# Batch loop of a paged attention layer: scores issued one more turn before the transposes, eight places for the probabilities, and each reciprocal queued a turn behind the maxima of its own batches

## The chip, the cores and the metric

The kernel runs on one core of one Trainium2 chip. The metric is the device time of one execution in microseconds (us); the median of three runs is 150.04 us. One further execution was profiled; its span is counted from its first to its last instruction.

Engine names in the rows: PE is TensorE's matmul and PEld its weight load, DVE is VectorE, ACT is ScalarE, POOL is GpSimd, SP is SyncE. PEclk is the clock that TensorE was granted, as a share of 2.4 GHz (0.50 is 1.2 GHz). L1108 is line 1108 of the kernel before; in the changed kernel the lines of the TensorE block stand one further down.

## The reference

32 batches of 32 tokens with 256 features go through four residual layers: `x + mix0`, `x + mix1`, `x + attention`, `x + (x W^T + adapter)`. The change lies in the attention layer. For it the following is computed (cut to what matters):

```
q, k, v = projections of x (8 query heads, 4 key heads, 32 features a head), rms norm and rotary turn of q and k
k_blocks, v_blocks <- k, v written at kv_lens + t          # paged cache, block_tables gives the pages
scores = einsum('bghtd,bgsd->bghts', q, k_all) * SCALE
allowed = (kpos <= pos) & (kpos > pos - 128)               # only a window of 128 keys
p = softmax(where(allowed, scores, -inf))
o = einsum('bghts,bgsd->bghtd', p, v_all)
x = x + o @ Wo.T
```

So of each batch only the 11 blocks (176 keys, `NKEY`) that its window can touch are read.

## The kernel before

Five engine programs are written out by hand, and counting semaphores tie them together. Each engine works through its own queue strictly as written. The first half (to about 72 us) reads indices, gathers weights and cache blocks, computes the first two layers and q, k and v, and lays out the keys of every batch in `KT`. The change begins at the batch loop that follows.

The loop has 18 turns, `u` = 0 to 17, of two batches each. On one batch the following is done, each step by its engine:

- **scores(b)**, PE, L1091: the scores of 2 groups of heads, 8 matmuls in the profile, into two of the four banks `S_BANK`. The banks of batch b are those of batch b-2, so it waits for the maxima of b-2 (`v_max`).
- **largest(b)**, DVE, L873: adds the mask, takes the row minimum (the scores carry a minus sign) and writes the masked scores to place `b % NP` of `P` in SBUF (named kz in the rows, since `P` lies in the buffer of the cleared keys, as do the values of the last eight batches, `last_values`). Two instructions, one a group.
- **the exponential**, ACT, L646: in place, with the row sum into `rsum`. Two instructions, each with the read of its accumulator.
- **normalise(b)**, DVE, L845: the reciprocal `rinv` of the row sums.
- **the scaling**, POOL, L499: multiplies `P` by `rinv`, in place. Two instructions (`g_norm`).
- **turn_probs(u)**, PE, L1108: transposes the probabilities of batches 2u and 2u+1 into the two banks `wide`, 16 transposes.
- **pt_out(u)**, ACT, L631: copies them to SBUF (`PT`, 88 x 1024).
- **weigh(b)**, PE, L1120: values times probabilities into bank 6, 16 matmuls in the profile for a batch.
- **heads_out(n)**, ACT, L637: copies the result of four batches (tile n) from bank 6 to `oT`.

For every two tiles there follow `project` (PE, L1136), `add_attention` (DVE, L852), `adapter_in` (PE, L1144), `pick_adapter` (DVE, L859), `adapter_out` (PE, L1154 and L1156) and `last_out` (DVE, L866), and SP stores the tile. Of four turns of the loop from u = 6 on, the first holds a `project`, the second an `adapter_in`, and the third and the fourth an `adapter_out` each.

In turn u before the change, PE issues scores(2u), scores(2u+1), the extra step of the turn if there is one, turn_probs(u-1), weigh(2u-4), weigh(2u-3). ACT issues the exponentials of 2u and 2u+1, pt_out(u-1) and, in odd turns, heads_out. DVE issues largest(2u), normalise(2u-1), largest(2u+1), normalise(2u) and then the turn's extra step. Turn 0 also has `new_values(5)` (PE, L1055) and the two halves of `add_new_values(5)` (DVE, L829), which write the last new values into the gathered cache rows. turn_probs(0) waits for both halves, and SP sends those rows to DRAM and reads them back for weigh.

The text speaks of a turn by its turn_probs: T(k) is turn_probs(k), which stands in turn k+1 of the loop before and after the change.

Of the kernel before, what the change touches and what calls it, by code (L numbers as in the profile page):

```python
# [6 lines left out]
B, T, D = 32, 32, 256  # L7
# [75 lines left out]
def build(nc, x, index_rows, fside, table, w0, w1, wqkvT_in, woT_in, norm_scales, kblocks, vblocks, w3T_in,  # L83
# [11 lines left out]
    with ctx:  # L95
# [92 lines left out]
        ang = vflat[:, 4864:5120].rearrange("p (n i) -> p n i", n=2 * NT)  # L188


        NP = 6
        masks = sb("masks", [128, B, NKEY], bf16)
        P = early[:, 0:NP * 2 * NKEY].rearrange("p (k g c) -> p k g c", k=NP, g=2)
        last_values = early[:, NP * 2 * NKEY:NP * 2 * NKEY + BLK * 128]
# [309 lines left out]
        def _(act):  # L504
# [133 lines left out]
                                     bank[O_BANK][:, 0:256].rearrange("p (b h t) -> p b h t", b=BT, h=2),  # L638
                                     ACT.Copy).then_inc(a_ot, 1)

            for u in range(B // 2 + 2):
                for b in (2 * u, 2 * u + 1):
                    if b < B:
                        act.wait_ge(v_max, 2 * b + 2)
                        for g in range(2):
                            nc.scalar.activation(P[:, b % NP, g, :], P[:, b % NP, g, :],  # L646
                                                 ACT.Exp, bias=nmax[:, b, g:g + 1], scale=-1.0,
                                                 accum_out=rsum[:, b, g:g + 1]).then_inc(a_exp, 1)
                if 1 <= u < B // 2 + 1:
                    pt_out(u - 1)  # L650
                if u >= 3 and u % 2 == 1:
                    heads_out((u - 3) // 2)
# [3 lines left out]
        def _(dve):  # L656
# [46 lines left out]
            for h in range(2):  # L703
                b = slice(B // 2 * h, B // 2 * h + B // 2)
# [86 lines left out]
            for m in range(NT // 2):  # L791
                t, u = slice(2 * m, 2 * m + 2), slice(NT + 2 * m, NT + 2 * m + 2)
# [50 lines left out]
            def normalise(b):  # L843
                dve.wait_ge(a_exp, 2 * (b + 1))
                V.reciprocal(rinv[:, b, :], rsum[:, b, :]).then_inc(v_rinv, 1)  # L845
# [22 lines left out]
            def largest(b):  # L868
                dve.wait_ge(p_s, b + 1)
                if b >= NP:  # L870
                    dve.wait_ge(p_pt, (b - NP) // 2 + 1)
                for g in range(2):
                    V.tensor_tensor_reduce(P[:, b % NP, g, :], bank[S_BANK[(2 * b + g) % 4]][:, 0:NKEY],  # L873
                                           masks[:, b, :], 1.0, BIG, ALU.add, ALU.min,
                                           nmax[:, b, g:g + 1]).then_inc(v_max, 1)

            dve.wait_ge(s_mask, 16 * BT * BT)
            for u in range(B // 2 + 1):
                if u < B // 2:
                    largest(2 * u)  # L880
                if 2 <= u < B // 2 + 1:
                    normalise(2 * u - 1)
                if u < B // 2:
                    largest(2 * u + 1)
                    normalise(2 * u)
                if u == 0:
                    add_new_values(5, range(0, 1))
                    normalise(1)
                    add_new_values(5, range(1, 2))
                if u == 3:  # L890
                    add_diagonal()
                if u % 4 == 2 and 6 <= u < 16:
                    add_attention((u - 6) // 4)
                if u % 4 == 3 and 6 <= u < 16:
                    pick_adapter((u - 7) // 4)
                if u % 4 < 2 and 8 <= u < 16:
                    last_out(2 * ((u - 8) // 4) + u % 4)
# [11 lines left out]
        def _(pe):  # L909
# [177 lines left out]
            def scores(b):  # L1087
                if b >= 2:
                    pe.wait_ge(v_max, 2 * b - 2)
                for g in range(G):  # L1090
                    last = M(bank[S_BANK[(2 * b + g // 2) % 4]][64 * (g % 2):64 * (g % 2) + 64, 0:NKEY],  # L1091
                             QT[32 * g:32 * g + 32, b, :], KT[32 * g:32 * g + 32, b, :], start=True, stop=True,
                             tile_position=(32 * g, 64 * (g % 2)))
                last.then_inc(p_s, 1)
# [62 lines left out]

            pe.wait_ge(a_t1, BLK)
            pe.wait_ge(a_qt, NT)
            for u in range(B // 2 + 2):  # L1160
                if u < B // 2:
                    scores(2 * u)
                    if u == 0:
                        pe.wait_ge(v_vadd, 10)
                    scores(2 * u + 1)
                if u == 0:
                    new_values(5)
                if u == 4:
                    pe.wait_ge(s_wo, 16)
                    pe.wait_ge(s_w3, 48)  # L1170
                    pe.wait_ge(v_w3, 2)
                if u % 4 == 2 and 6 <= u < 16:
                    project((u - 6) // 4)
                if u % 4 == 3 and 6 <= u < 16:
                    adapter_in((u - 7) // 4)
                if u % 4 < 2 and 8 <= u < 16:
                    adapter_out(2 * ((u - 8) // 4) + u % 4)
                if u == B // 2:
                    project(3)
                if 1 <= u < B // 2 + 1:  # L1180
                    turn_probs(u - 1)
                if u == B // 2:
                    adapter_out(4)
                if 2 <= u < B // 2 + 2:
                    weigh(2 * u - 4)
                    weigh(2 * u - 3)
# [50 lines left out]
```

## Time and profile before

| | |
|---|---|
| median of three runs | 150.04 us (148.76, 150.04, 150.15) |
| profiled execution, its own time | 148.14 us |
| its span, first to last instruction | 146.3 us |
| mean granted PE clock | 0.93 |
| busy: PE, DVE, ACT, POOL | 120.5, 83.2, 89.7, 66.4 us |
| batch loop with what follows it | from 72.4 us to the end |

The profiled execution took 148.14 us, which is 1.84 us more than its span; this part lies outside the first and last instruction. Busy times of different engines overlap, so they don't add up to the span. A digit row gives tenths of a slice of 3.66 us. The profiled execution was faster than each of the three timed runs, by 0.6 to 2.0 us.

### The profile page before, as it was taken

The numbers are of one execution on the slowest core, as the hardware profiler recorded it, in microseconds if no ns is written. First come the engines' busy times: TensorE is split into PE (matmuls) and PEld (weight loads), VectorE is DVE, ScalarE is ACT, GpSimd is POOL, SyncE is SP. The second block draws the span as 40 slices with busy tenths as digits, with TensorE's granted clock in tenths as the row PEclk, the third lists the DMA queues.
The fourth block names the chain that finished last, engine by engine and source line by source line (L and its number), as shares of the span: only waits on it lengthen the run. The fifth ranks groups of instructions, "written<-read, shape, count | busy, mean of one in ns | idle before, by whom it ended". The sixth has DMA issues, their size and how long they took to land.

```text
span 146.3 us, 4265 instructions
## 1 busy us (share of the span) xinstructions
PE 120.5 (82%) x1650; PEld 91.2 (62%) x1650; DVE 83.2 (57%) x328; ACT 89.7 (61%) x265; POOL 66.4 (45%) x121
## 2 busy tenths in 40 slices
PE   0009989978999989999755796699999999997992
PEld 0009945555899955777644565477677667766891
DVE  0699199597078999975585322334544545451241
ACT  0302726898799945445749667574888688865300
POOL 2277777480079999800044334422554354434000
PEclk9999999999999999999996555559999999999999
DMA  2498089999835663007778936887011001100112
GB/s 66 103 285 281 13 246 244 336 255 251 255 137 109 143 130 99 0 0 255 215 162 178 225 159 113 100 100 91 6 36 39 1 7 36 40 4 0 38 38 74
DMA packets 13496, 17.82 MB, mean 122 GB/s; under 512 B 5924, under 2 KB 11908, under 8 KB 12420
## 3 DMA queue, kind: packets, MB, share of 16 engines
q1 hardware_dynamic: 12162, 11.42, 32.2%
q0 software_dynamic: 1056, 5.90, 14.6%
q8 instruction: 13, 0.21, 0.7%
q10 hardware_dynamic: 258, 0.23, 0.5%
q14 instruction: 7, 0.06, 0.2%
HBM read 12.17 MB, written 3.93 MB: 110 GB/s over the span
## 4 chain that ended last, share of the span: by engine, by line
PE 66%; ACT 14%; DVE 8%; issue 4%; POOL 4%; DMA 2%; SPq 0%; DVEq 0%
PE bank L1120 7%; PE bank L1108 7%; PE bank L1091 6%; PE bank L1136 6%; PE bank L1000 5%; PE bank L953 5%; PE bank L1154 5%; PE bank L1047 4%; PE bank L1042 4%; PE bank L920 4%; ACT kz L646 4%; POOL kz L499 4%; PE bank L1030 2%; PE bank L1003 2%; DMA ca<-in_const_a 2%
## 5 line engine op out<-in xcount | busy, mean ns | idle before, releaser
L499 POOL TENSOR_SCALAR kz<-kz,rinv 128x176 f32<-128x176 f32 x64 | 25.7, 414 | 46.3 <-DVE rinv L845 46.2
L646 ACT ACTIVATE kz<-kz,nmax 128x176 f32<-128x176 f32 x64 | 27.5, 430 | 12.8 <-DVE nmax L873 12.8
L873 DVE CUSTOM_DVE_ANT_0 kz<-bank,masks 128x176 f32<-128x176 f32 x64 | 18.8, 333 | 21.5 <-PE bank L1091 21.5
L631 ACT ACTIVATE scratch<-bank 88x1024 f32<-88x1024 f32 x16 | 16.2, 1010 | 5.1 <-PE bank L1108 5.1
L1108 PE MATMUL bank<-cb,kz 64*88 64x64 f32 x256 | 12.1, 244 | 8.0 <-POOL kz L499 8.0
L1108 PEld LDWEIGHTS bank<-cb,kz 64*88 64x88 f32 x256 | 9.5, 136 | 13.9 <-POOL kz L499 11.3
L1091 PE MATMUL bank<-KT,scratch 32*64 32x176 f32 x256 | 15.7, 367 | 0.7 <-ACT scratch L555 0.7
L616 ACT ACTIVATE KT<-bank 128x352 f32<-128x352 f32 x16 | 6.8, 477 | 9.0 <-PE bank L1047 9.0
L493 POOL TENSOR_TENSOR kraw<-vraw,keep 112x512 f32<-112x512 f32 (+1 forms) x12 | 12.1, 1049 | 0.1
L485 POOL TENSOR_TENSOR kz<-kraw,keep 112x512 f32<-112x512 f32 x8 | 8.1, 1054 | 8.6 <-ACT keep L587 8.6
L646 ACT ACTIVATION_READ_ACCUMULATOR kz<-kz,nmax 128x1 f32 x64 | 12.0, 187 | 0.0
L433 POOL DMA_INDIRECT wg<-in_mix_weights,idx x8 | 8.5, 1065 | 6.7 <-DVE idx L680 4.6
L1091 PEld LDWEIGHTS bank<-KT,scratch 32*64 32x64 f32 x256 | 9.3, 151 | 3.0 <-issue 1.6
L953 PE MATMUL bank<-w_sb,kz 128*128 128x32 f32 x32 | 7.0, 401 | 4.2 <-DVE kz L705 4.2
L920 PE MATMUL bank<-xs,wg 32*32 32x256 f32 x128 | 9.8, 463 | 0.6 <-DVE wg L728 0.6
L845 DVE RECIPROCAL rinv<-rsum 128x2 f32<-128x2 f32 x32 | 5.2, 163 | 8.5 <-ACT kz L646 8.4
L829 DVE TENSOR_TENSOR kraw<-bank,kraw 112x512 f32<-112x512 f32 (+1 forms) x12 | 7.8, 686 | 3.2 <-PE bank L1055 3.1
L1136 PE MATMUL bank<-scratch 128*128 128x256 f32 (+1 forms) x40 | 8.9, 367 | 0.9 <-ACT scratch L637 0.8
L953 PEld LDWEIGHTS bank<-w_sb,kz 128*128 128x128 f32 x32 | 6.9, 332 | 4.3 <-issue 4.3
L1120 PE MATMUL bank<-scratch,vraw 88*32 88x64 f32 x384 | 9.6, 253 | 0.0
L1154 PE MATMUL bank<-w3T,scratch 128*128 128x256 f32 x32 | 8.7, 396 | 0.0
L1136 PEld LDWEIGHTS bank<-scratch 128*128 128x128 f32 x40 | 6.8, 204 | 2.9 <-ACT scratch L637 1.7
(157 smaller groups left out, 240.5 us busy)
## 6 DMA issues: line engine op xcount, KB each, us to landing
vraw<-v_home SPq DMA_DIRECT2D x24, 88.0 KB
v_home<-kraw SPq DMA_DIRECT2D x2, 896.0 KB, 4.9
masks<-tile_masks SPq DMA_DIRECT2D x16, 88.0 KB, 2.2
xs<-in_x SPq DMA_DIRECT2D x2, 512.0 KB, 5.3
v_home<-kraw SPq DMA_DIRECT2D x1, 1024.0 KB, 8.7
out_dram<-xs SPq DMA_DIRECT2D x8, 128.0 KB, 1.7
kz<-v_home SPq DMA_DIRECT2D x8, 88.0 KB
wqkvT<-in_wqkvT SPq DMA_DIRECT2D x1, 512.0 KB, 5.8
```

Source lines behind the costliest of these rows:

```text
L493: pool.tensor_tensor(dst[:, g, :, :], raw[:, g, :, :], flags[:, g, :, :], ALU.mult).then_inc(g_zv, 1)
L499: pool.tensor_scalar(P[:, b % NP, g, :], P[:, b % NP, g, :], rinv[:, b, g:g + 1], 1.0, ALU.mult, ALU.mult).then_inc(g_norm, 1)
L631: nc.scalar.activation(PT[0:HK, u % 2, :, :], wide[0:HK, :, :], ACT.Copy).then_inc(a_pt, 1)
L646: nc.scalar.activation(P[:, b % NP, g, :], P[:, b % NP, g, :], ACT.Exp, bias=nmax[:, b, g:g + 1], scale=-1.0, accum_out=rsum[:, b, g:g + 1 ...
L873: V.tensor_tensor_reduce(P[:, b % NP, g, :], bank[S_BANK[(2 * b + g) % 4]][:, 0:NKEY], masks[:, b, :], 1.0, BIG, ALU.add, ALU.min, nmax[:, ...
L920: last = M(out[q], weights[q], rows[q], start=True, stop=True, tile_position=(32 * b, 32 * b), **kw)
L953: last = M(bank[PICK_BANK][:, 32 * n:32 * n + 32], pick0[:, k, 128 * n:128 * n + 128], w0_sb[:, k, :], start=(k == 0), stop=(k == 1))
L1091: last = M(bank[S_BANK[(2 * b + g // 2) % 4]][64 * (g % 2):64 * (g % 2) + 64, 0:NKEY], QT[32 * g:32 * g + 32, b, :], KT[32 * g:32 * g + 32 ...
L1108: last = X(wide[0:HK, r, at:at + 64], P[rows, b % NP, g, HK * c:HK * c + HK], ident[rows, rows], tile_position=(64 * r, 0))
L1120: last = M(bank[O_BANK][32 * g:32 * g + 32, 64 * (b % BT):64 * (b % BT) + 64], V2[b // 8][0:HK, b % 8, 128 * c + 32 * g:128 * c + 32 * g + ...
L1136: last = M(bank[SUM_BANK[k]][:, 128 * tiles * c:128 * tiles * (c + 1)], woT[:, h, 128 * c:128 * c + 128], oT[:, h, places(k), :], start=(h ...
L1154: M(out_cols(n), x3T[:, c, n % 2, :], w3T[:, c, :], start=(c == 0), stop=False)
```

## The change

`NP`, the places for probabilities in `P`, goes from 6 to 8; `last_values` starts behind them and moves with them. The loops of PE, ACT and DVE begin at u = -1. In turn u PE issues the scores of batches 2u+2 and 2u+3, and ACT their exponentials; turn_probs(u-1), pt_out(u-1) and the two weigh stay in the turn in which they stood. DVE issues largest(2u+2), normalise(2u), largest(2u+3), normalise(2u+1). In turn 0 the two halves of add_new_values(5) stand behind normalise(0) and normalise(1), with largest(3) between them. POOL's program and SP's are as before.

```diff
-        NP = 6
+        NP = 8
...
-            for u in range(B // 2 + 2):
-                for b in (2 * u, 2 * u + 1):
+            for u in range(-1, B // 2 + 2):
+                for b in (2 * u + 2, 2 * u + 3):
                     if b < B:
                         act.wait_ge(v_max, 2 * b + 2)
...
-            for u in range(B // 2 + 1):
-                if u < B // 2:
-                    largest(2 * u)
-                if 2 <= u < B // 2 + 1:
-                    normalise(2 * u - 1)
-                if u < B // 2:
-                    largest(2 * u + 1)
+            for u in range(-1, B // 2 + 1):
+                if u < B // 2 - 1:
+                    largest(2 * u + 2)
+                if 0 <= u < B // 2:
                     normalise(2 * u)
                 if u == 0:
                     add_new_values(5, range(0, 1))
-                    normalise(1)
+                if u < B // 2 - 1:
+                    largest(2 * u + 3)
+                if 0 <= u < B // 2:
+                    normalise(2 * u + 1)
+                if u == 0:
                     add_new_values(5, range(1, 2))
...
-            for u in range(B // 2 + 2):
-                if u < B // 2:
-                    scores(2 * u)
-                    if u == 0:
+            for u in range(-1, B // 2 + 2):
+                if u < B // 2 - 1:
+                    scores(2 * u + 2)
+                    if u == -1:
                         pe.wait_ge(v_vadd, 10)
-                    scores(2 * u + 1)
-                if u == 0:
+                    scores(2 * u + 3)
+                if u == -1:
                     new_values(5)
```

The start of the loop on DVE, as the difference of the two queues. L873 is largest (each instruction with the read of its accumulator behind it), L845 normalise, L829 a half of add_new_values(5):

```order
 L873 ISA kz,nmax<-bank,masks 128x176
 L873 ISA nmax 128x1
+L873 ISA kz,nmax<-bank,masks 128x176
+L873 ISA nmax 128x1
+L873 ISA kz,nmax<-bank,masks 128x176
+L873 ISA nmax 128x1
 L845 RECIPROCAL rinv<-rsum 128x2
 L829 TENSOR_TENSOR kraw<-bank,kraw 128x4x128
+L873 ISA kz,nmax<-bank,masks 128x176
+L873 ISA nmax 128x1
+L873 ISA kz,nmax<-bank,masks 128x176
+L873 ISA nmax 128x1
 L845 RECIPROCAL rinv<-rsum 128x2
 L829 TENSOR_TENSOR kraw<-bank,kraw 128x4x128
```

The maxima of batch 2 now stand ahead of normalise(0), and those of batch 3 between the two halves of add_new_values(5).

The end of the loop on PE, before the change: from the extra step of turn 14 (project, L1136) to that of turn 16 (L1136 again). L1108 is turn_probs, L1120 two weigh, L1091 the scores of two batches, L1144 adapter_in:

```order
L1136 MATMUL bank<-scratch 128x256 x4
L1108 MATMUL bank<-cb,kz 88x64 x16
L1120 MATMUL bank<-scratch,kz 32x64 x16
L1091 MATMUL bank<-KT,scratch 64x176 x8
L1144 MATMUL bank<-scratch,abT 128x256 x2
L1108 MATMUL bank<-cb,kz 88x64 x16
L1120 MATMUL bank<-scratch,kz 32x64 x16
L1136 MATMUL bank<-scratch 128x128 x4
```

The same place in the changed kernel, where each line number is one higher:

```order
L1137 MATMUL bank<-scratch 128x256 x4
L1109 MATMUL bank<-cb,kz 88x64 x16
L1121 MATMUL bank<-scratch,kz 32x64 x16
L1145 MATMUL bank<-scratch,abT 128x256 x2
L1109 MATMUL bank<-cb,kz 88x64 x16
L1121 MATMUL bank<-scratch,kz 32x64 x16
L1137 MATMUL bank<-scratch 128x128 x4
```

The last pair of scores no longer stands between weigh and adapter_in in turn 15; it stands in turn 14, and each other pair one turn earlier than before, up to the first one, which stands in turn -1.

## Rows read from the trace of the kernel before

**Rows 1.** The page, second part: granted PE clock in 40 slices of the span.
```profile
PEclk9999999999999999999996555559999999999999
```

**Rows 2.** Chain of waits, 79 to 100 us: start, duration, what.
```profile
79.85 1.08 PE bank L1108 x16
80.93 1.01 PE bank L1120 x32
81.94 0.84 PE bank L1091 x8
...
83.15 0.25 DVE kz L873
...
83.58 0.81 POOL kz L499 x2
84.44 1.08 PE bank L1108 x16
...
93.81 1.08 PE bank L1108 x16
...
95.90 1.38 PE bank L1091 x16
97.28 2.61 PE bank L1136 x8
```

**Rows 3.** Stretches: us, busy PE, PEld, DVE, ACT, POOL, PEclk, DMA share, GB/s.
```profile
78.00:79.00 1.00, 0.10 (x4) 0.00 (x0) 0.82 (x7) 1.00 (x5) 0.80 (x3) 0.58 0.78 149
...
84.44:89.22 4.78, 3.47 (x64) 2.52 (x65) 1.92 (x13) 3.41 (x11) 1.75 (x4) 0.50 0.37 137
...
98.00:99.00 1.00, 1.00 (x5) 0.80 (x4) 0.17 (x1) 1.00 (x5) 0.68 (x2) 0.68 0.81 99
```

**Rows 4.** Timeline of ACT in one turn at the low clock.
```profile
83.45 0.44 ACT L646 ACTIVATE kz<-kz,nmax 128x176 f32<-128x176 f32 x1 [1.23 <-DVE nmax L873]
...
84.74 0.43 ACT L646 ACTIVATE kz<-kz,nmax 128x176 f32<-128x176 f32 x1
...
85.56 1.02 ACT L631 ACTIVATE scratch<-bank 88x1024 f32<-88x1024 f32 x1 [0.30 <-PE bank L1108]
86.59 0.38 ACT L637 ACTIVATE scratch<-bank 128x256 f32<-128x256 f32 x1
```

**Rows 5.** Timeline from T(6), behind an adapter_in, to T(7), behind an adapter_out.
```profile
103.21 0.65 PE L1108 MATMUL bank<-cb,kz 64*88 64x64 f32 x16 [0.34 <-POOL kz L499]
...
105.62 0.44 ACT L646 ACTIVATE kz<-kz,nmax 128x176 f32<-128x176 f32 x1 [0.41 <-DVE nmax L873]
...
106.62 0.65 PE L1108 MATMUL bank<-cb,kz 64*88 64x64 f32 x16
```

**Rows 6.** Timeline of the loop's end.
```profile
126.24 1.99 PE L1136 MATMUL bank<-scratch 128*128 128x256 f32 x8
...
128.17 0.65 PE L1108 MATMUL bank<-cb,kz 64*88 64x64 f32 x16
128.27 0.69 DVE L852 TENSOR_TENSOR scratch<-bank,xs 128x512 f32<-128x512 f32 x1 [0.51 <-PE bank L1136]
...
129.33 0.82 PE L1091 MATMUL bank<-KT,scratch 32*64 32x176 f32 x16
130.08 1.13 PE L1144 MATMUL bank<-scratch,abT 128*128 128x256 f32 x4
...
133.60 1.16 PE L1136 MATMUL bank<-scratch 128*128 128x128 f32 x8 [0.81 <-ACT scratch L637]
```

**Rows 7.** Timeline of the loop's first turns.
```profile
74.22 0.83 PE L1091 MATMUL bank<-KT,scratch 32*64 32x176 f32 x16
...
74.80 0.69 DVE L829 TENSOR_TENSOR kraw<-bank,kraw 128x512 f32<-128x512 f32 x1
...
76.25 0.33 DVE L873 CUSTOM_DVE_ANT_0 kz<-bank,masks 128x176 f32<-128x176 f32 x1
...
76.69 0.65 PE L1108 MATMUL bank<-cb,kz 64*88 64x64 f32 x16 [1.64 <-POOL kz L499]
```

## The prediction

> **What bounds the kernel now.** I read the clock row of the page first, then the chain of waits through the batch loop, then stretches and single instructions inside it. The clock row [rows 1] shows one low stretch, slices 22 to 27 of 40; everywhere else the clock is full. It falls near 78 us (mean 0.58 in 78 to 79, where PE is busy 0.10 of 1.00 us) and comes back near 98.6 us (mean 0.68 in 98 to 99, PE busy all of it) [rows 3]. Inside it the loop runs T(1) to T(5).
>
> The chain there goes round in one pattern [rows 2]: turn_probs 1.08, weigh 1.01, the first of two scores 0.84 (what of them lies on the chain), then the maxima on DVE, two scalings on POOL of 0.81, and only then the next turn_probs. PE stands still at the end of each round. The turns T(1) to T(4) take 84.44 - 79.85 = 4.59, 89.22 - 84.44 = 4.78 and 93.81 - 89.22 = 4.59 us; in the second PE is busy 3.47 [rows 2, 3]. The reason is DVE's queue and not any slow engine. normalise(2u-1) stands behind largest(2u), largest(2u) waits for scores(2u), and PE issues those scores only behind weigh of the turn before. So the reciprocal of batch 2u-1, whose exponential has long been done, comes out at 83.4 instead of two microseconds earlier, and POOL and T(2) with it. The row to see is that POOL's 0.81 ends the wait at each T, behind a DVE step that is not on the same batch.
>
> At full clock the same pattern stands, but the extra step of a turn (1.1 to 2 us of PE work between scores and turn_probs) fills most of the gap. Only the turns with adapter_in keep a wait for POOL, 0.34 us at T(6) [rows 5]; T(10) and T(14) have the same 0.34. The turns with project and adapter_out have none; there PE is the bound. Without an extra step a turn at full clock is 130.08 - 128.17 = 1.91 us of PE work, and the adapter_out adds 106.62 - 103.21 - 1.91 = 1.50 [rows 5, 6].
>
> **The change, part by part.**
>
> *The three low-clock turns.* Now the probabilities of T(u-1) come from scores issued a whole turn earlier: normalise(2u-1) follows largest(2u+1), whose scores stand in PE's turn u-1, ahead of T(u-2) and two weigh. Behind that DVE step POOL needs 0.81 for the last batch [rows 2], while PE has still 1.08 + 1.01 + 1.38 to do at the low clock, so the wait for POOL goes [rows 2]. What is late next? PE itself, at 1.08 + 1.01 + 1.38 = 3.47 us a turn [rows 2] (from T(4) at 93.81 to project(0) at 97.28 it runs without a stop). ACT has four exponentials, the last starting 1.29 behind the first and taking 0.43, then the copy of 1.02, and in every other turn 0.38 [rows 4]: 1.72 + 1.02 + 0.19 = 2.93 a turn, below 3.47. There is a loop through both as well: T(u) waits for pt_out(u-1), which needs T(u-1) and stands behind the exponentials of the scores of turn u. From T to the second next pt_out that is 1.08 + 1.01, about 1.5 from the start of the scores to the first exponential (81.94 to 83.45 [rows 2, 4]), 1.72 and 1.02: 6.3 us for two turns, or 3.2 a turn, below 3.47 too. Three turns of 4.59 + 4.78 + 4.59 = 13.96 become 3 x 3.47 = 10.41: **-3.55 us**. The turn from T(4) to T(5) has no such wait (3.47 + 2.61 = 6.08 [rows 2]) and stays. Bounds: if ACT or the loop sets the pace with small gaps of its own, 3.8 a turn, it is -2.6; it can't be more than -3.55 at this clock.
>
> *The adapter_in turns.* T(6) and T(10) lose 0.34 each: **-0.68**. ACT follows, since it had 0.41 to spare before the next exponential [rows 5]. T(14) is counted in the next item.
>
> *The end of the loop.* The last pair of scores leaves turn 15. adapter_in(2) can start at 129.33 instead of 130.08, 0.75 earlier. It needs add_attention(2) before it, 128.27 + 0.69 = 128.96 [rows 6], so it isn't late. T(14) then loses the 0.75 and its wait of 0.34: **-1.09**. Behind it project(3) waited 0.81 for ACT's copies of T(14) [rows 6]; the copy started as soon as the transposes were there, so it moves with T(14), and the exponentials that stood ahead of it now stand a turn earlier. All that follows project(3) stays as it is.
>
> *The start.* This part costs. DVE now has largest(2) ahead of normalise(0), and largest(3) between the halves of add_new_values(5). The scores of 2 and 3 start at 74.22 [rows 7]; the first maxima come 0.70 to 0.75 behind their scores elsewhere, so largest(2) runs at about 74.95 to 75.45 instead of 76.25 [rows 7], normalise(0) and the first half (0.69) end at about 76.2 instead of 75.5, then largest(3) to 76.75, normalise(1) and the second half to 77.6. POOL scales batch 1 by about 77.9, and T(0) starts near 78.0 instead of 76.69 [rows 7]. Ahead of T(1) stand two more scores and, on ACT, four more exponentials ahead of pt_out(0). I put T(1) at 80.5 to 81.0 instead of 79.85: **+0.9**, with bounds of +0.2 (PE had two idle stretches of 1.6 and 1.8 us here that can take the scores) and +2.0 (if the first exponentials, T(0) and pt_out(0) fall one behind the other). The second half of add_new_values(5) ends 1.2 us later, but the rows of cache that SP sends out then aren't issued before 78.6 anyway, since SP is still at its earlier transfers, so no value arrives later.
>
> *The eight places.* largest(2u+2) waits for T(u-3), which ended a whole turn ahead of the scores that it needs. With six places it would wait for T(u-2), which also stands ahead of those scores on PE. So the places cost nothing and bring nothing; all of the sum comes from the order.
>
> Sum: -3.55 - 0.68 - 1.09 + 0.9 = **-4.4 us**, from 148.14 to 143.7 in the terms of the profiled execution. The three timed runs stand 0.6 to 2.0 above that execution with a median 1.90 above it. I take the difference as it is and get 150.04 - 4.4 = **145.6 us**.
>
> **The clock, and the rivals.** The sum leaves the clock where it is: low from about 78 to the middle of project(0). It falls at the same place in all likelihood, since PE is idle as much between 75 and 80 us as before. Whether it rises at the same place is the open question. Before, T(2) to T(3) had PE busy 3.47 of 4.78 us and the clock stayed at 0.50 [rows 3]; it rose inside project(0), when PE had run without a stop since T(4) at 93.81 [rows 2]. After the change PE doesn't stop from about T(1) on.
>
> *Rival 1, the clock rises early*, around T(2) or T(3), because PE is never idle. Then three turns go at ACT's pace of 2.93, say 3.05, and not 3.47: 1.25 less; and project(0) takes 1.99, as project(2) does [rows 6], instead of 2.61: 0.6 less. 145.6 - 1.85 = **143.7 us**. For it: PE is busy all the time. Against it: one third of these turns are transposes, and the row does not tell if they serve as well as the other work.
>
> *Rival 2, the clock rises later.* In the run before, the stretch that ended with the rise was weigh, scores and project, 94.9 to 98.6, with no transposes in it. After the change project(0) is reached 2 to 3 us earlier and T(5) with its transposes follows before 98.6. If the clock then comes back only in turn 7, T(5), weigh and scores run at 3.47 instead of 1.91 (+1.56) and the rest of project(0) at the low clock too (+0.8): 145.6 + 2.35 = **147.9 us**. The Trainium skill, page "TensorE: Matmul & The Clock Gate", section "Part 4: PE-mode transpose", speaks for this rival: it says that the full clock doesn't engage for transpose-mode work, which does not count as busy in the same way. By that rule the dense turns with 1.08 of 3.47 us in transposes would not bring the clock back, and 143.7 would be out; no row here has transposes alone, so the trace can't confirm it.
>
> *Rival 3, slower than before.* The same mechanism, but the clock stays low through T(5) to T(8). Each such turn costs 1.56, and its extra step (1.50 for an adapter_out) about 1.2 more by the ratio 3.47/1.91. Rival 2 and two more turns: 147.9 + 2 x 2.7 = **153.3 us**. It decides from the second low turn behind T(5) on. Against it: PE has work without a stop in those turns, most of it no transposes, as it had when the clock rose before.
>
> *Rival 4, another wait takes the place of POOL's.* ACT's pt_out holds T and weigh: it stands behind the exponentials of a pair that isn't needed until two turns later. If the low-clock turns stay at 3.8 to 4.0 (-2.0 instead of -3.55) and the start costs +2.0 instead of +0.9, it is 145.6 + 1.55 + 1.1 = **148.2 us**. For it: ACT's first exponential of a turn already waits at 83.45 for the maxima [rows 4]. Against it: 2.93 and 3.2 are both below 3.47.
>
> **How the numbers follow.** The forecast 145.6 has 0.43, rival 1 has 0.25, rival 2 has 0.15, rival 4 has 0.12, rival 3 has 0.05. The range leaves out rival 3 and some of the edges of 1 and 4: low end 143.7 less 0.5 for the unknown start, 143.2; high end 148.4. A measurement of this kernel tells about 1%, 1.5 us, from no change. Faster by over 1% is below 148.5: nearly all of the forecast, of rivals 1 and 2, and over half of rival 4, together 0.88. Within 1%: 0.07. Slower: 0.05.
>
> **What would show it.** In the changed profile, no wait of PE's turn_probs for POOL from T(2) on; low-clock turns of about 3.5 us from T to T; T(1) near 80.7; adapter_in turns of 3.06 and not 3.40; and project(3) 1.1 us nearer to project(2). The row of granted clock tells the forecast from rivals 1 to 3: low until slice 26 or 27, until 24, or beyond 28. If turn_probs or weigh wait for ACT L631 by more than 0.3 us a turn in T(2) to T(4), it is rival 4. The forecast is wrong in size above all if the clock moves, since one low turn more or less is worth 0.4 to 1.5 us.

## The result and the profile after

The changed kernel takes 142.43 us (median of ten runs, 140.94 to 148.22) against 148.78 us of the kernel before (ten runs, 147.32 to 150.15). The ratio is **0.950, 95% interval 0.946 to 0.953**: 5.0% faster. A ratio with an interval leaves out, of each kernel, the runs more than 1.5% above its fastest (of the changed kernel's ten, five of 143.6 to 148.2 us), while the medians keep all runs. The forecast had 145.6 us from 150.04, which is a ratio of 0.970. The sign was right and the size too small. The profiled execution took 140.85 us, its span is 139.0 us and its mean granted clock 0.975 instead of 0.93.

The clock row of the page after, to be held against [rows 1]:

```profile
PEclk9999999999999999999999658999999999999999
```

The low stretch is about seven us long, over three slices of 3.5 us, and no longer about twenty, over six of 3.66. Stretches of the kernel after (us, busy PE, PEld, DVE, ACT, POOL, PEclk, DMA share, GB/s), as in [rows 3]:

```profile
77.00:78.00 1.00, 0.60 (x14) 0.60 (x16) 1.00 (x9) 0.78 (x4) 0.62 (x2) 0.80 0.79 136
...
81.00:84.00 3.00, 3.00 (x63) 2.09 (x60) 0.59 (x5) 1.92 (x7) 0.56 (x2) 0.50 0.93 194
84.00:85.00 1.00, 1.00 (x38) 0.92 (x42) 1.00 (x10) 0.95 (x5) 0.81 (x2) 0.78 0.62 232
85.00:88.00 3.00, 2.18 (x89) 1.70 (x78) 1.50 (x11) 3.00 (x12) 2.25 (x7) 1.00 0.36 145
```

The clock falls inside 77 to 78 us and is back inside 84 to 85, where before it came back at 98.6. Between 85 and 88 ACT is busy all of 3.00 us and PE 2.18: the bound has moved. The timeline of PE shows the turns (L1109 is turn_probs, T(1) to T(5), then T(6)); it answers to [rows 2, 5]:

```profile
80.46 1.08 PE L1109 MATMUL bank<-cb,kz 64*88 64x64 f32 x16 [0.73 <-POOL kz L499]
...
83.86 0.90 PE L1109 MATMUL bank<-cb,kz 64*88 64x64 f32 x16
...
86.91 0.65 PE L1109 MATMUL bank<-cb,kz 64*88 64x64 f32 x16 [0.82 <-ACT scratch L631]
...
89.79 0.65 PE L1109 MATMUL bank<-cb,kz 64*88 64x64 f32 x16 [0.89 <-ACT scratch L631]
...
92.57 1.99 PE L1137 MATMUL bank<-scratch 128*128 128x256 f32 x8 [0.79 <-ACT scratch L637]
94.50 0.65 PE L1109 MATMUL bank<-cb,kz 64*88 64x64 f32 x16
...
97.48 0.65 PE L1109 MATMUL bank<-cb,kz 64*88 64x64 f32 x16
```

Behind T(1) no turn_probs waits for POOL. The turns take 3.40, 3.05, 2.88 and 4.71 us where they took 4.59, 4.78, 4.59 and 6.02. What PE waits for now, once the clock is back, is ACT: its copy of the last transposes (L631) and of the four batches for project(0) (L637). The chain of waits says it in one stretch; it runs through ACT for most of 84 to 92.5 us:

```profile
84.83 1.03 ACT kz L646 x5
85.86 0.91 ACT scratch L631
86.77 0.27 ACT scratch L637
...
87.27 1.47 ACT kz L646 x7
88.74 0.91 ACT scratch L631
...
89.96 1.38 ACT kz L646 x6
91.34 0.91 ACT scratch L631
92.25 0.28 ACT scratch L637
92.57 1.99 PE bank L1137 x8
```

The end, against [rows 6]: T(13) at 122.02, T(14) at 124.24, project(3) at 126.27.

```profile
122.02 0.65 PE L1109 MATMUL bank<-cb,kz 64*88 64x64 f32 x16
...
123.18 1.13 PE L1145 MATMUL bank<-scratch,abT 128*128 128x256 f32 x4
124.24 0.65 PE L1109 MATMUL bank<-cb,kz 64*88 64x64 f32 x16
...
126.27 1.16 PE L1137 MATMUL bank<-scratch 128*128 128x128 f32 x8 [0.80 <-ACT scratch L637]
```

The account of the 7.3 us between the two spans, by the two timelines:

| stretch | before | after | difference | forecast |
|---|---|---|---|---|
| start of the kernel to the first scores | 72.38 | 72.14 | -0.24 | 0 |
| first scores to T(1) | 7.47 | 8.32 | +0.85 | +0.9 |
| T(1) to T(5) | 19.98 | 14.04 | -5.94 | -3.55 |
| T(5) to T(13) | 28.34 | 27.52 | -0.82 | -0.68 |
| T(13) to project(3) | 5.43 | 4.25 | -1.18 | -1.09 |
| project(3) to the end | 12.70 | 12.73 | +0.03 | 0 |

One term is far off, T(1) to T(5), and it is off by 2.4 us.

The wait for POOL that the timeline names at T(1) is not the one that ends last. turn_probs waits both for the scaling and for pt_out of the turn before:

```profile
77.59 0.44 ACT L646 ACTIVATE kz<-kz,nmax 128x176 f32<-128x176 f32 x1 [0.22 <-DVE nmax L873]
77.73 1.57 POOL L499 TENSOR_SCALAR kz<-kz,rinv 128x176 f32<-128x176 f32 x4 [0.38 <-DVE rinv L845]
...
79.31 1.00 ACT L631 ACTIVATE scratch<-bank 88x1024 f32<-88x1024 f32 x1
```

The four scalings that T(1) needs are over at 79.30. pt_out(0) ends at 80.31, 0.15 us ahead of T(1), and it stands right behind a row of exponentials.

### The profile page after: what moved, and what is told of

The parts are those of the page before. It is cut to its first block, busy times and chain, and to the rows that moved or that the text cites. A ratio compares the mean times of both kernels' runs of the same rounds, so it can differ in the third digit from the quotient of the medians.

```text
span 139.0 us, 4263 instructions
## 1 busy us (share of the span) xinstructions
PE 116.4 (84%) x1650; PEld 88.3 (64%) x1650; DVE 82.2 (59%) x328; ACT 89.0 (64%) x265; POOL 66.0 (48%) x121
## 4 chain that ended last, share of the span: by engine, by line
PE 68%; ACT 17%; DVE 6%; issue 4%; DMA 2%; POOL 1%; SPq 0%; DVEq 0%; ACTq 0%
PE bank L1092 6%; PE bank L1137 6%; PE bank L1109 6%; PE bank L1121 5%; PE bank L1001 5%; PE bank L954 5%; PE bank L1155 5%; ACT kz L646 5%; PE bank L1048 5%; PE bank L1043 4%; PE bank L921 4%; PE bank L1145 3%; PE bank L1056 3%; ACT scratch L631 3%; PE bank L1031 3%
## 5 line engine op out<-in xcount | busy, mean ns | idle before, releaser
L873 DVE CUSTOM_DVE_ANT_0 kz<-bank,masks 128x176 f32<-128x176 f32 x64 | 18.9, 334 | 18.4 <-PE bank L1092 18.4
L631 ACT ACTIVATE scratch<-bank 88x1024 f32<-88x1024 f32 x16 | 16.1, 1007 | 4.9 <-PE bank L1109 4.9
L1092 PE MATMUL bank<-KT,scratch 32*64 32x176 f32 x256 | 14.7, 344 | 1.8 <-DVE nmax L873 1.1
L1109 PEld LDWEIGHTS bank<-cb,kz 64*88 64x88 f32 x256 | 8.9, 129 | 8.2 <-POOL kz L499 5.0
L1109 PE MATMUL bank<-cb,kz 64*88 64x64 f32 x256 | 11.3, 233 | 2.9 <-ACT scratch L631 1.7
L1092 PEld LDWEIGHTS bank<-KT,scratch 32*64 32x64 f32 x256 | 8.6, 141 | 4.3 <-DVE nmax L873 1.9
L829 DVE TENSOR_TENSOR kraw<-bank,kraw 112x512 f32<-112x512 f32 (+1 forms) x12 | 7.8, 683 | 3.2 <-PE bank L1056 3.1
L1137 PE MATMUL bank<-scratch 128*128 128x256 f32 (+1 forms) x40 | 8.2, 348 | 1.7 <-ACT scratch L637 1.6
L866 DVE COPY xs<-bank 128x256 f32<-128x256 f32 x8 | 3.4, 425 | 9.6 <-PE bank L1157 9.6
L1137 PEld LDWEIGHTS bank<-scratch 128*128 128x128 f32 x40 | 6.3, 190 | 3.3 <-ACT scratch L637 2.8
L1001 PE MATMUL bank<-wqkvT,xs 128*128 128x256 f32 x32 | 8.3, 383 | 0.0
```

The costliest lines, as they stand in the source:

```text
L631: nc.scalar.activation(PT[0:HK, u % 2, :, :], wide[0:HK, :, :], ACT.Copy).then_inc(a_pt, 1)
L1001: M(bank[ZQ_BANK[m]][:, 256 * (n % 2):256 * (n % 2) + 256], x2T[:, n, c, :], wqkvT[:, c, 0:256], start=(c == 0), stop=(c == 1))
L1109: last = X(wide[0:HK, r, at:at + 64], P[rows, b % NP, g, HK * c:HK * c + HK], ident[rows, rows], tile_position=(64 * r, 0))
L1137: last = M(bank[SUM_BANK[k]][:, 128 * tiles * c:128 * tiles * (c + 1)], woT[:, h, 128 * c:128 * c + 128], oT[:, h, places(k), :], start=(h ...
```

## The experiments

The kernel before ran beside each group. What low clock a run had is read from its mean granted clock: 0.93 is the low stretch of [rows 1], about 20 us (2 x 0.07 x 146), 0.975 is about 7 us (2 x 0.025 x 139), 1.00 is none.

| kernel | median, us | granted clock of its runs | before beside it |
|---|---|---|---|
| changed kernel | 142.43 | 0.950 to 0.976 | 148.78 |
| recip_first | 141.74 | 0.965 to 0.988 | 148.79 |
| after_np6 | 141.49 | 0.964 to 0.988 | 148.79 |
| before_fill | 145.49 | 0.964 to 0.988 | 148.79 |
| before_warm | 145.08 | 0.965 to 0.988 | 148.79 |
| scores_ahead_only | 148.71 | 0.920 to 0.976 | 148.48 |
| before_full | 142.77 | 0.988 to 1.000 | 148.48 |
| after_full | 140.38 | 0.988 to 1.000 | 148.48 |
| copy_shared | 139.46 | 0.954 to 0.988 | 148.48 |
| before_fill_transposes | 144.01 | 0.964 to 0.988 | 146.88 |
| old_start | 141.93 | 0.965 to 0.987 | 146.88 |
| shared_and_filled | 139.01 | 1.000 | 146.88 |
| recip_shared_filled | 140.94 | 1.000 | 146.88 |

A kernel whose clock stretch differs from run to run has a wide set of times (the changed kernel had 140.9 to 141.2 at a clock of 0.975 and 143.6 to 144.8 at 0.950 to 0.964, with one of 148.2 at 0.953 that its clock doesn't explain), so the experiments with the clock held at 1.00 tell most.

### What part of the change does it

**recip_first**: the kernel before, with only the reciprocal moved.

```diff
             for u in range(B // 2 + 1):
-                if u < B // 2:
-                    largest(2 * u)
                 if 2 <= u < B // 2 + 1:
                     normalise(2 * u - 1)
+                if u < B // 2:
+                    largest(2 * u)
                 if u < B // 2:
                     largest(2 * u + 1)
                     normalise(2 * u)
```

> The order of scores and the six places stay as in the kernel before; only DVE issues normalise(2u-1) ahead of largest(2u) instead of behind it. Theory A (the whole loss was the reciprocal queued behind maxima that wait for PE): T(1) to T(5) go at PE's or ACT's pace, 3.5 us at the low clock and 2.9 to 3.1 at full clock, as in the changed kernel; no start cost (T(1) near 79.9), no 0.75 us gained at the end. About 142 us, within 1 us of the changed kernel. Rival B (the scores have to be a turn ahead too, since exponential, reciprocal and scaling of a batch are now all behind its own scores): T still waits for POOL, 0.5 us or more a turn, and the time is 145 to 147 us.

Measured: 141.74 us (140.86 to 146.94), 0.953 of the kernel before beside it. Theory A. Moving one DVE instruction of 0.17 us per turn gives nearly the whole gain of the change: five of its six runs took 140.9 to 142.2 us, where the changed kernel's at a clock of 0.975 took 140.9 to 141.2. The turns of its profile, to be held against those of the changed kernel:

```profile
80.27 1.08 PE L1108 MATMUL bank<-cb,kz 64*88 64x64 f32 x16 [1.74 <-POOL kz L499]
...
83.68 1.08 PE L1108 MATMUL bank<-cb,kz 64*88 64x64 f32 x16
...
87.12 0.65 PE L1108 MATMUL bank<-cb,kz 64*88 64x64 f32 x16 [0.55 <-POOL kz L499]
...
89.96 0.65 PE L1108 MATMUL bank<-cb,kz 64*88 64x64 f32 x16 [0.85 <-POOL kz L499]
...
94.57 0.65 PE L1108 MATMUL bank<-cb,kz 64*88 64x64 f32 x16
```

3.41, 3.44, 2.84 and 4.61 us. T does wait for POOL here, 0.55 and 0.85, but in a turn of 2.84 us, which is ACT's pace. ACT has no time to spare either, so the wait costs nothing yet.

**scores_ahead_only**: the changed kernel, with the reciprocals back behind maxima that wait for PE's newest scores.

```diff
                 if u < B // 2 - 1:
                     largest(2 * u + 2)
-                if 0 <= u < B // 2:
-                    normalise(2 * u)
+                if 1 <= u < B // 2 + 1:
+                    normalise(2 * u - 1)
...
                 if u < B // 2 - 1:
                     largest(2 * u + 3)
                 if 0 <= u < B // 2:
-                    normalise(2 * u + 1)
+                    normalise(2 * u)
                 if u == 0:
-                    add_new_values(5, range(1, 2))
+                    add_new_values(5, range(0, 2))
```

Both halves of add_new_values(5) now stand together behind normalise(0), and normalise(1) behind largest(4), so the start is another one too.

> The changed kernel (scores a turn ahead, eight places), but each reciprocal back behind maxima that PE's newest scores release: DVE issues largest(2u+2), normalise(2u-1), largest(2u+3), normalise(2u). Theory A (the reciprocal's place alone made the gain): PE's turn_probs wait for POOL as in the kernel before, 1.1 us a turn at the low clock, the clock comes back late, and the time is that of the kernel before less about 1 us for the shorter end, 147.5 to 149. Rival B (it is the scores' lead that made it): below 144.

Measured: 148.71 us, ratio 0.990 (0.984 to 0.997). Theory A: the pattern of [rows 2] is back, and by the medians (148.71 against 148.48) the lead of the scores, the eight places and the shorter end together bring nothing. The 1% of the ratio isn't shown to be theirs: it rests on three runs at a clock of 0.941 to 0.976, while the thirteen runs of the kernel before beside them were at 0.919 to 0.942. In the profiled execution the end is 1.2 us shorter as after the change, but from the first scores to T(1) it takes 9.97 us where the changed kernel takes 8.32; this part comes from the first two reciprocals and the moved halves, and not from the later turns. Its chain of waits:

```profile
82.64 1.08 PE bank L1107 x13
83.72 1.01 PE bank L1119 x32
84.73 0.84 PE bank L1090 x8
...
85.94 0.25 DVE kz L873
86.20 0.09 DVE rinv L845
...
86.37 0.92 POOL kz L499 x2
87.29 0.04 issue
87.33 1.08 PE bank L1107 x14
```

The scores are a turn ahead, and still it is 4.69 us from T to T, since DVE takes the reciprocal behind the maxima (L873) and these behind PE.

**after_np6**: the changed kernel with `NP = 6`.

```diff
-        NP = 8
+        NP = 6
```

> The changed kernel with six places for probabilities instead of eight. Theory A (the places bring nothing, largest(2u+2) waits for T(u-2), which PE issues ahead of the scores that it needs): the time of the changed kernel, 141 to 144 us, and no row in which DVE waits for PE's turn_probs. Rival B (the two spare places take up a wait): 0.3 us a turn more, 145 us or over.

Measured: 141.49 us (140.77 to 143.86). Theory A: the places bring nothing, and in its profile DVE never waits for turn_probs.

**old_start**: the changed kernel with DVE's first turn in the old order.

```diff
+                if u == 0:
+                    normalise(0)
+                    add_new_values(5, range(0, 1))
+                    normalise(1)
+                    add_new_values(5, range(1, 2))
                 if u < B // 2 - 1:
                     largest(2 * u + 2)
-                if 0 <= u < B // 2:
+                if 1 <= u < B // 2:
                     normalise(2 * u)
-                if u == 0:
-                    add_new_values(5, range(0, 1))
...
```

> The changed kernel, with DVE's order in turn 0 as before: normalise(0), half, normalise(1), half of add_new_values(5), and only then largest(2) and largest(3). Theory A (the start's cost of 0.85 us is the two pairs of maxima in front of T(0) on DVE): T(0) and T(1) come 0.5 us or more earlier counted from the first scores, 140.5 us. Rival B (the cost is the four exponentials in front of pt_out(0) on ACT, which come later in this order): T(1) 0 to 0.6 us later, 141 to 141.6 us.

Measured: 141.93 us (140.46 to 147.13). From the first scores to T(1) it is 81.51 - 72.44 = 9.07 us, 0.75 more than after the change, and T(1) waits for ACT:

```profile
81.51 1.08 PE L1110 MATMUL bank<-cb,kz 64*88 64x64 f32 x16 [1.42 <-ACT scratch L631]
```

Rival B, with a little more than it expected. In both profiles T(1) follows the end of pt_out(0) by 0.14 to 0.15 us, and pt_out(0) stands right behind the exponentials (at 79.31 to 80.31 in the changed kernel, 80.37 to 81.37 here). What delays T(1) is the row of exponentials in front of pt_out(0), and the change's own order of the first turn, with largest(2) ahead, is the better one.

### What the clock did, and why

**before_fill**: two needless matmuls in PE's idle stretch in each of turns 3, 4 and 5 of the kernel before. They write to a bank that nothing reads there.

```diff
+            def fill(bank_no, n):
+                for _ in range(n):
+                    M(bank[bank_no][:, 0:128], ident, ident, start=True, stop=True)
...
+                if 3 <= u < 6:
+                    fill(TAIL_BANK, 2)
                 if 1 <= u < B // 2 + 1:
                     turn_probs(u - 1)
```

> The kernel before with two needless 128x128 matmuls into an unused bank between the scores and turn_probs in turns 3, 4 and 5, where PE stands idle for 1.1 us a turn at the low clock. Theory A (it is PE's idle time in these turns that keeps the clock low, and their transposes don't matter): the clock comes back near 85 to 89 us instead of 98.6, T(3) to T(5) come in 3.1 to 3.3 us a turn and project(0) takes 2.0, in all 3 to 4 us less: 145 us. Rival B (the clock came back early in the changed kernel for another reason): clock low until 98 us, time as before, 148.5 to 150.

**before_fill_transposes**: the same with four transposes instead.

```diff
+            def fill(bank_no, n):
+                for _ in range(n):
+                    X(bank[bank_no][:, 0:128], ident, ident)
...
+                if 3 <= u < 6:
+                    fill(TAIL_BANK, 4)
```

> The kernel before with four needless 128x128 transposes (not matmuls) in the idle stretch of turns 3, 4 and 5, about as much PE time as the two matmuls of before_fill. Theory A (a gap filled with transposes brings the clock back as well as one filled with matmuls): granted clock of the run 0.96 to 0.99 and 143 to 146 us, as with before_fill. Rival B (transposes don't bring the clock back, as the Trainium skill has it in its section on PE-mode transposes): granted clock 0.93 and 148 to 149 us, as before.

Measured: 145.49 us (142.76 to 148.04) and 144.01 us (143.26 to 145.89), each run at a clock of 0.964 to 0.988. The clock rows of their pages, matmuls first:

```profile
PEclk9999999999999999999998557999999999999999
```

```profile
PEclk9999999999999999999999559999999999999999
```

Theory A in both: in these profiles the clock is back inside 87 to 88 us with the matmuls and inside 85 to 86 with the transposes, where before it was 98.6, two to three turns later. By the medians, work that does nothing makes the kernel 2% faster. For the matmuls the runs spread over 5 us, so their number is rough. The transposes serve as well as the matmuls. The Trainium skill's rule on transposes, weighed in the prediction (page "TensorE: Matmul & The Clock Gate", section "Part 4: PE-mode transpose"), is not borne out here: the measurement decides. The dense turns of the changed kernel, 1.08 us of transposes in 3.40, say the same. No run has transposes alone. The kernel before beside the transposes had two of seven runs at 0.964 and 0.976 itself, with 144.65 and 144.45 us. So the clock can come back early without any filler, the gain of the fillers over such runs is only about 0.5 us, and what the fillers change is how often it comes back early: in all nine runs with either, and in three of the 14 runs of the kernel before beside them.

**before_warm**: six needless matmuls in each of the two idle stretches ahead of T(0) and T(1), with the same `fill`.

```diff
+                if u == 1:
+                    fill(T1_BANK[0], 6)
+                if u == 2:
+                    fill(TAIL_BANK, 6)
```

> The kernel before with six needless 128x128 matmuls in each of PE's two idle stretches ahead of T(0) and T(1) (1.6 and 1.8 us). Theory A (the clock falls at 78 us because PE is idle there, and all that the low clock costs is in T(1) to T(5)): the clock stays full throughout; the turns T(1) to T(5) still wait for POOL but take 3.1 to 3.3 us, and the time is 142.5 to 144 us. Rival B (the loop of waits takes 4.6 us a turn whatever the clock): 147 us or more with a full clock.

Measured: 145.08 us (143.65 to 146.24). Neither as expected: the clock didn't fall at 78 us, but it fell ten microseconds later, at about 88 us, 1.2 us behind the start of T(3). PE was busy just then, but had stood idle for 1.4 and 1.6 us ahead of T(2) and T(3). The turn T(2) to T(3) at full clock is there to read, 86.81 - 83.21 = 3.60 us with 1.61 of wait for POOL:

```profile
83.21 0.65 PE L1108 MATMUL bank<-cb,kz 64*88 64x64 f32 x16 [1.41 <-POOL kz L499]
...
86.81 0.65 PE L1108 MATMUL bank<-cb,kz 64*88 64x64 f32 x16 [1.61 <-POOL kz L499]
...
90.50 1.08 PE L1108 MATMUL bank<-cb,kz 64*88 64x64 f32 x16 [1.10 <-POOL kz L499]
```

So with the two idle stretches at the start filled, the clock falls later in the loop, behind these waits; where they are filled too (before_full, next) it doesn't fall.

**before_full** and **after_full**: fillers in all idle stretches up to project(0), in the kernel before and in the changed one.

before_full is before_warm with a `fill(TAIL_BANK, 4)` in each of the turns 3, 4 and 5 as well. after_full has `fill(T1_BANK[0], 1)` in turn 1 and `fill(TAIL_BANK, 2)` in turns 2 to 5 at the same place, and in turn 1 also:

```diff
+                    if u == 1:
+                        fill(T1_BANK[0], 1)
                     scores(2 * u + 2)
+                    if u == 1:
+                        fill(T1_BANK[0], 2)
```

> The kernel before with needless matmuls in all of PE's idle stretches up to project(0): 6, 6, 4, 4, 4 of them in turns 1 to 5. The clock should stay full through the loop (0.99 or more for the run). Then T(1) to T(4) take 3.55 to 3.6 each, as the first two of these turns did in the run with the two stretches filled, and the time is 143 to 144 us. What it stands above the changed kernel with a full clock is the wait itself, without the clock: theory A (the wait is worth 0.6 to 0.7 us a turn at full clock) 3 to 3.5 us together with 1.0 to 1.5 for the later turns and the end; rival B (nearly all of the gain was the clock) under 1.5 us.

> The changed kernel with needless matmuls in its idle stretches up to project(0) (4 before T(0), 2 in each of turns 2 to 5). The clock should stay full. Theory A (with the wait gone the turns before project(0) go at ACT's pace, 2.9 to 3.05 us, whatever the clock, and only one or two turns at 3.4 are left to win): 140 to 140.8 us, 0.5 to 1 us below the changed kernel's usual 141.0. Rival B (PE sets the pace): T to T in 2.5 us and 139 us or less.

Measured: 142.77 us (142.62 to 144.59) and 140.38 us (139.58 to 142.45); ratios to the kernel before 0.966 (0.957 to 0.975) and 0.945 (0.935 to 0.955). Both profiles have a clock of 1.00; they took 142.74 and 139.87 us. At full clock the order alone is worth 142.74 - 139.87 = 2.9 us by these two executions, and 2.4 by the medians. That lies between the two theories of before_full, nearer to A, and after_full is in its theory A by the time, though its first turns are shorter than expected there (2.61 and 2.66 us). The rest of the 7.3 is the clock: the low stretch cost the kernel before 148.14 - 142.74 = 5.4 us, and it costs the changed one 140.85 - 139.87 = 1.0 us.

The same stretches as above, read from the four profiles, place both parts:

| stretch | before | before_full | after_full | changed |
|---|---|---|---|---|
| first scores to T(1) | 7.47 | 7.48 | 8.30 | 8.32 |
| T(1) to T(5) | 19.98 | 14.34 | 12.86 | 14.04 |
| T(5) to T(13) | 28.34 | 28.49 | 27.51 | 27.52 |
| T(13) to project(3) | 5.43 | 5.44 | 4.26 | 4.25 |

All of the clock's part lies in T(1) to T(5): 5.64 us before and 1.18 after. There the waits that the change takes away are worth only 1.48 at full clock; the rest of the 2.9 lies in the later turns and at the end, less the 0.8 of the start.

### What bounds the turns now

**copy_shared**: the changed kernel, with half of the copy of the transposes on DVE for T(0) to T(4).

```diff
+                if u < SHARED:
+                    nc.scalar.activation(PT[0:HK, u % 2, 0, :], wide[0:HK, 0, :], ACT.Copy).then_inc(a_pt, 1)
+                else:
                     nc.scalar.activation(PT[0:HK, u % 2, :, :], wide[0:HK, :, :], ACT.Copy).then_inc(a_pt, 1)
...
+                if 1 <= u < SHARED + 1:
+                    dve.wait_ge(p_pt, u)
+                    if u >= 3:
+                        dve.wait_ge(p_o, 2 * u - 4)
+                    V.tensor_copy(PT[0:HK, (u - 1) % 2, 1, :], wide[0:HK, 1, :]).then_inc(v_pt, 1)
```

`SHARED` is 5; the second piece stands on DVE at the end of turn u, and `turn_probs` and `weigh` of these batches wait for `v_pt` too.

> The changed kernel with half of the copy pt_out(0) to pt_out(4) done by DVE (one of the two banks) and half by ACT. Theory A (ACT is the bound in T(2) to T(5)): the copy on ACT falls from 1.0 to about 0.6, T to T from 2.9 to about 2.5 at full clock, and project(0) starts 1 to 1.5 us earlier: 139.5 to 140.5 us. Rival B (the loop from T through the copy to the next T is the bound, or DVE's part comes later than ACT's did): no change, 141 us or over.

Measured: median 139.46 us, 139.1 to 139.5 in three of its four runs and 149.5 in the fourth, whose clock of 0.954 doesn't account for its length (the cause is open); ratio 0.940 (0.931 to 0.948). Theory A. ACT's and DVE's half of one copy, and the next T:

```profile
86.50 0.69 DVE L900 COPY scratch<-bank 88x512 f32<-88x512 f32 x1
...
87.47 0.57 ACT L634 ACTIVATE scratch<-bank 88x512 f32<-88x512 f32 x1
...
88.14 0.65 PE L1121 MATMUL bank<-cb,kz 64*88 64x64 f32 x16 [0.35 <-issue]
```

ACT's part fell from 1.00 to 0.57, and T(3) to T(4) from 2.88 to 88.14 - 85.81 = 2.33 us.

**shared_and_filled**: copy_shared with the fillers of after_full. **recip_shared_filled**: recip_first with the shared copy and fillers of 6, 6, 2, 2, 1. Their edits are those shown above, put together.

> The changed kernel with both additions: half of pt_out(0) to pt_out(4) on DVE and needless matmuls in PE's idle stretches up to project(0). Theory A (ACT's load and the clock add up): 138 to 138.8 us with a granted clock of 0.99 or more. Rival B (with ACT relieved the fillers stand in PE's way): 139.4 us, as copy_shared, or more.

> recip_first (order of scores and six places as before, only the reciprocal moved ahead) with half of pt_out(0) to pt_out(4) on DVE and fillers of 6, 6, 2, 2, 1 matmuls in turns 1 to 5. Theory A (scores a turn ahead are worth nothing in sum, 0.75 us at the end against 0.85 at the start): within 0.5 us of shared_and_filled. Rival B (without the lead, exponential, reciprocal and scaling of a pair lie behind its own scores and T waits for POOL once ACT is relieved): 0.5 to 1.5 us above it.

Measured: 139.01 us (138.33 to 139.39) and 140.94 us (140.19 to 141.90), all runs of both at a clock of 1.00. shared_and_filled is the fastest version found, 2.4% below the changed kernel by the medians and 1.4% below that kernel's runs at 0.975 (on another chip, whose own runs of the kernel before were at 146.88). It missed its expectation of 138 to 138.8 by a little. Between the two, rival B, with more than the 1.5 us that it allowed: 1.9 us. In the profile of recip_shared_filled the reciprocal waits for its exponential, up to 0.5 us in each of these turns, and the shared copy and the maxima stand behind it on the same queue:

```profile
84.14 0.17 DVE L850 RECIPROCAL rinv<-rsum 128x2 f32<-128x2 f32 x1 [0.51 <-ACT kz L651]
```

The profiles (138.65 and 141.9 us) place the difference: T(1) to T(5) takes 12.06 and 12.78 us, T(13) to project(3) 4.26 and 5.45. So once ACT is relieved, the lead of the scores is worth something: 0.7 us in those four turns, and 1.2 at the end, against 0.4 that it costs between the first scores and T(1) (7.84 and 7.47). That makes 1.5 us for the lead, though the fillers of the two kernels are not the same. The rest of what lies between these two executions is not the order's. 0.85 lies before the loop (the first scores at 72.18 and 73.03), where the kernels don't differ, and 0.87 in the later turns (27.77 and 28.64 from T(5) to T(13)), all of it in one stop of PE in the middle of T(8) that waits for nothing the profile shows:

```profile
103.08 0.36 PE L1120 MATMUL bank<-cb,kz 64*88 64x64 f32 x5
104.32 0.54 PE L1120 MATMUL bank<-cb,kz 64*88 64x64 f32 x11 [0.88 <-issue]
```

## Why the prediction was too small

**What bounds the kernel.** Right. The reciprocal queued behind maxima that wait for PE was nearly the whole loss: undoing it alone gives 0.953 by the medians (recip_first), and keeping it while everything else is changed gives 148.71 us against 148.48 (scores_ahead_only). But the prediction named a cure that is more than was needed. It said that the probabilities "come from scores issued a whole turn earlier", and the runs show that the lead of the scores isn't needed for it: with the old order of scores the turns are 3.41, 3.44, 2.84 and 4.61 us. The lead is worth something only once ACT is relieved.

**The low-clock turns, -3.55 us: the step that failed.** The size for a turn at the low clock was right: T(1) to T(2) took 3.40 us against 3.47. Then the clock came back at about 84.5 us and not in project(0), and the step "the sum leaves the clock where it is" fell. Measured is -5.94 for T(1) to T(5). That is rival 1, which had a chance of 0.25. The prediction held the transposes against it. What the trace had was an idle stretch of 1.1 to 1.3 us in each of the turns at a clock of 0.50, and it couldn't tell that stretch from the transposes as the cause. before_fill and before_fill_transposes do: fill the stretch, with either, and the clock comes back two to three turns earlier.

**Rival 1 was mis-sized too**, at -1.85. Its three turns came out near what was worked out (9.33 us, three times 3.11; the prediction had 3.05), in part by luck: the first was a turn at the low clock, 3.40, and only the other two, 3.05 and 2.88, went at ACT's pace. In the turn with project(0) it counted only what project saves, 0.6. The transposes, weigh and scores ahead of it run at full clock as well, so the turn went from 6.08 to 4.71, which is 1.37. ACT and no longer PE set its length: project(0) waited 0.79 for the copy.

**Where the 7.3 us come from.** By the profiles of before_full and after_full the new order as a whole is worth 2.9 us at full clock, and the shorter low stretch the other 4.4. In T(1) to T(5), where the forecast had -3.55 for waits at the low clock, it is 1.5 for the waits at full clock and 4.5 for the clock. The wait on TensorE's path was paid twice here: for its length, and for the clock that stayed down while it repeated.

**The adapter_in turns, the end and the start.** -0.82 for T(5) to T(13) against -0.68, -1.18 against -1.09, and +0.85 against +0.9: right. T(6) and T(10) gained 0.42 each, 0.08 more than their wait. Of the start the number is right and the working only in part: T(0) came 0.95 later counted from the first scores, against 1.3, and by old_start and the end of pt_out(0) the cost at T(1) is the exponentials ahead of pt_out(0) on ACT, which the prediction named together with DVE's order; it didn't tell the two apart.

**The eight places.** Right: no effect (after_np6).

**Rival 2, 3 and 4.** The clock didn't come back late. PE does wait for ACT, up to 0.89 us a turn, but only once the clock is full, in turns of 2.9 us. So rival 4's wait is there, and its price is not. The prediction's sign for it, a wait for L631 of more than 0.3 us in T(2) to T(4), came true (0.82 and 0.89) in a run that was faster than forecast: it tells ACT's pace, and not a loss.

**The base.** The forecast of 145.6 started from a median of three runs, 150.04; ten runs have 148.78. Of the 3.2 us between 145.6 and 142.4, 1.3 is this. The profiled execution, 148.14, was the better base: 143.7 by the sum, 140.85 measured.

## What to carry to other kernels

In a queue that runs in order, look at what each short instruction stands behind, not only at how long it takes: 0.17 us of DVE work behind a wait that it didn't need cost 5% here. Where PE has a short stop in every turn and the rows show the low clock, price a cure at both clocks, and if a filler in the stop brings the clock back, reckon with that case. These are one kernel's runs; they don't give the chance for another. When the waited-for engine changes (POOL before, ACT after), share that engine's load next: here half a copy moved to DVE gave about another 1%.

## What the runs showed of the hardware

- Transposes bring the clock back as matmuls do: with four needless transposes a turn all four runs had a granted clock of 0.964 to 0.988, where 13 runs of the kernel before in the group of before_full had 0.919 to 0.942 (of the seven runs of the kernel before beside the transposes themselves, five had 0.930 to 0.941 and two 0.964 and 0.976). No run here has transposes alone.
- Work that nobody reads made this kernel faster: 142.6 to 142.8 us in three of four runs of before_full against 148.5, with 24 more matmuls in the queue.
- The same kernel gets different clock stretches from run to run. The kernel before had runs of 144.45 us at 0.976 and of 149.29 us at 0.931 on one chip. The two kernels whose clock was 1.00 in every run spread over 1.1 and 1.7 us.
- An 88 x 512 copy from PSUM takes 0.57 us on ACT and 0.69 us on DVE; the 88 x 1024 copy on ACT takes 1.00.
